# A guessed start for the first top-p search, choices moved into the graph stage, and a product turned mid-way

## Chip and metric

The kernel runs on one core of a Trainium2 chip. The metric is the device time of one launch in microseconds: 985.7 us, the median of three runs (985.6 to 989.47).

## What is computed

Two residual layers on 1354 nodes of 512 features. The first has two steps; in each an adjacency A is made from features by top-p (0.9) over a softmax, and used beside the row-scaled given graph R:

```python
def _adj_from_feats(Xa, W1, W2, W3):
    logits = (Xa @ W1) @ W2 @ (Xa @ W3).T
    # keep the largest entries of each row until their softmax sums to 0.9; softmax over those
...
h = relu(layernorm(x))
R = (adj + I) / rowsum(adj + I)
Xf, Xa, Z = h, h, 0
for s in range(2):
    A = _adj_from_feats(Xa, W1, W2, W3)
    Xf, Xa = R @ Xf, A @ Xa
    Z = Z + Xf @ U1s[s] + Xa @ U2s[s]
x = x + layernorm(h + Z) * gamma + beta
x = x + (1e-8 * ones) @ normalised((adj + adj.T) / 2 + I) @ relu(layernorm(x))   # adjacency with dinv on both sides
```

## The kernel before

Rows lie in 11 tiles of 128 (the last has 74). The first logits are made tile by tile: TensorE multiplies, VectorE takes the row maximum, ScalarE the exponential, with two banks in turn. Then comes the graph stage: for each tile TensorE turns a panel of adj, multiplies it with the features (33 matmuls), turns the previous product and multiplies it with U1 (a tile of g), while VectorE makes low parts (`rg1_step`) and, between them, searches the top-p threshold of all rows by 5 evaluations of 11 tiles: three halvings and two interpolations in mass. After the search, for each tile `choose` zeroes what lies above the threshold's upper end, takes the next eight candidates and flags rows that are still short; `weigh` reads the joined flag, runs more rounds if it is set, and leaves the weights, which TensorE turns and multiplies with the features in the weights stage. The second logits and a second search follow, with five tiles evaluated by ScalarE, then the last products.

Of the kernel before, what the change touches and what calls it, by code (L numbers as in the profile page):

```python
# [20 lines left out]

# [1 line left out]

# [6 lines left out]
I32 = mybir.dt.int32  # L32
# [8 lines left out]
LAYER_EPS = 1e-5  # L41


HALVINGS = (3, 3)

ACT_TILES = 5
AIMS = ((3.0, 3.0), (4.4, 2.7, 4.1, 3.1))

ROUNDS = (1, 2)
MORE_ROUNDS = 2  # L50
# [3 lines left out]
def gnn_kernel(nc, x, adj, w1, w2, w3, u1_0, u1_1, u2_0, u2_1, gamma, beta, out):  # L54
# [10 lines left out]
    FLOOR = (1 - TOP_P) * 0.999 / N  # L65

    CEILING = 1.001


    BT = 512 // P  # L70
# [14 lines left out]
    with ctx:  # L85
# [3 lines left out]
        def sem(name):  # L89
            return ctx.enter_context(nc.semaphore(name))  # L90
# [38 lines left out]
        sums, squares = pairs[:, 12:14], pairs[:, 14:16]  # L129
        act_scratch = small[:, 3:4]  # L130
        eps_column = small[:, 2:3]
        turn = sb("turn", [P, 32], BF16)
        turned_flags = sb("turned_flags", [P, 32], BF16)

        S, T, lo, hi, m_lo, m_hi, t_try, m_try, nmax, rD, rowsum, colsum, rR, dinv = (
            state[:, k * NT:(k + 1) * NT] for k in range(14))
# [5 lines left out]

        minus_try, sign_sum = colsum, nmax
        reach = m_lo
        up, down = mask[:, 0:NT], mask[:, NT:2 * NT]

        def Et(i):
# [227 lines left out]
        try_made = sem("try_made")  # L375
        act_scratched = sem("act_scratched")
        act_evaluated = sem("act_evaluated")


        def uses(i):  # L380
# [372 lines left out]
        def _(act):  # L753
# [147 lines left out]

            row_sum(0)
            panel_high_part(0)
            for i in range(NT):
                if i + 1 < NT:
                    row_sum(i + 1)
                    panel_high_part(i + 1)
                if i >= 1:
                    t_high_part(NT + i - 1)
                act.wait_ge(rR_made, i + 1)  # L910
                product_out(i, rR)
                if i >= 1:
                    g_high_part(i - 1)
# [57 lines left out]

            scratched = [0]
            share = NT - ACT_TILES
            for r in range(HALVINGS[1] + len(AIMS[1])):
                act.wait_ge(try_made, r + 1)
                for k in range(ACT_TILES):
                    for i, n in V_AFTER.items():
                        if n // share == r and V_SLOT[i] == k:
                            v_high_part(i)
                    act_evaluate(NT - ACT_TILES + k)  # L980

                act.wait_ge(act_scratched, scratched[0])
                nc.scalar.copy(act_scratch, act_scratch).then_inc(act_evaluated, 1)
# [105 lines left out]
        def _(dve):  # L1089
# [104 lines left out]
            def row_max(s, i):  # L1194
                dve.wait_ge(logits_made, NT * s + i + 1)
                R = rows(i)
                nc.vector.tensor_reduce(nmax[0:R, i:i + 1], BIG[i % 2][0:R, 0:N], AX.X, ALU.max,  # L1197
                                        negate=True).then_inc(max_made, 1)

            for i in range(NT):  # L1200
                row_max(0, i)
# [13 lines left out]
            def column_sum(i):  # L1215


                dve.wait_ge(panel_high, i + 1)
                c = BIG[i % 2][:, 0:NW].rearrange("p (k c) -> p k c", c=P)[:, :, 0:rows(i)]
                if i == 0:  # L1220
                    link(nc.vector.tensor_reduce(colsum, c, AX.X, ALU.add))
                else:
                    link(nc.vector.tensor_reduce(up_f, c, AX.X, ALU.add))
                    link(nc.vector.tensor_tensor(colsum, colsum, up_f, ALU.add))

            def row_scale(i):
                dve.wait_ge(row_summed, i + 1)
# [90 lines left out]
                link(nc.vector.tensor_tensor(t_try, t_try, m_try, ALU.mult))  # L1318
                link(nc.vector.tensor_tensor(t_try, t_try, hi, ALU.add))

            def search(s, between):

                dve.wait_ge(exp_made, NT * (s + 1))
                nc.vector.tensor_scalar(lo, S, FLOOR, None, ALU.mult)
                nc.vector.memset(hi, CEILING)
                nc.vector.tensor_scalar(T, S, TOP_P, None, ALU.mult)
                nc.vector.tensor_copy(m_lo, S)
                link(nc.vector.memset(m_hi, 0.0))
                n = 0
                for r in range(HALVINGS[s] + len(AIMS[s])):  # L1330
                    if r < HALVINGS[s]:
                        halve()
                    else:
                        interpolate(AIMS[s][r - HALVINGS[s]])
                    if s:

                        nc.vector.tensor_scalar(minus_try, t_try, -1.0, None, ALU.mult).then_inc(try_made, 1)  # L1337
                    for i in range(NT - ACT_TILES * s):
                        evaluate(i)
                        between(n)  # L1340
                        n += 1
                    if s:


                        dve.wait_ge(act_evaluated, r + 1)
                        a = slice(NT - ACT_TILES, NT)
                        link(nc.vector.scalar_tensor_tensor(out=sign_sum[:, a], in0=sign_sum[:, a], scalar=float(N),
                                                            in1=t_try[:, a], op0=ALU.add, op1=ALU.mult))
                        link(nc.vector.scalar_tensor_tensor(out=m_try[:, a], in0=sign_sum[:, a], scalar=0.5,
                                                            in1=m_try[:, a], op0=ALU.mult, op1=ALU.add))  # L1350
                    narrow()


            freed = [0]
# [57 lines left out]
            def weigh(s, i):  # L1412

                R = rows(i)
                dve.wait_ge(flags_joined, NT * s + i + 1)
                link(nc.vector.tensor_scalar(flag[0:1, 1:2], flag_sum(NT * s + i), 1.0, None, ALU.min))
                short = dve.value_load(flag[0:1, 1:2].bitcast(I32), min_val=0, max_val=2 ** 30)
                with dve.If(short > 0):
                    nc.vector.tensor_copy(cum[0:R, 0:1], reach[0:R, i:i + 1])
                    dve.drain()  # L1420
                    with dve.Fori(0, MORE_ROUNDS):
                        round_of_eight(i, drained)

                    nc.vector.memset(turn[:, :], 0.0)
                    dve.drain()
                    nc.vector.tensor_tensor(turn[0:R, 0:1], cum[0:R, 0:1], T[0:R, i:i + 1], ALU.is_lt)
                    dve.drain()
                    nc.vector.transpose(turned_flags[:, :], turn[:, :])
                    dve.drain()
                    nc.vector.tensor_reduce(small[:, 1:2], turned_flags[:, :], AX.X, ALU.max)  # L1430
                    dve.drain()
                    counts = [dve.value_load(small[q:q + 1, 1:2].bitcast(I32), min_val=0, max_val=2 ** 30)
                              for q in range(0, P, 32)]
                    for q in range(4):
                        with dve.If(counts[q] > 0):
                            with dve.Fori(0, ALL_ROUNDS):
                                round_of_eight(i, drained)
                            dve.drain()
                        dve.drain()
                reciprocal = nc.vector.reciprocal(rD[0:R, i:i + 1], rD[0:R, i:i + 1])  # L1440
                if s == 0:
                    link(reciprocal)
                else:
                    reciprocal.then_inc(taken, 1)
                nc.vector.tensor_tensor(Et(i), Et(i), xs(i), ALU.subtract).then_inc(weights_made, 1)  # L1445


            row_scale(0)
            column_sum(0)
            panel_low_part(0)  # L1450
            every0 = HALVINGS[0] + len(AIMS[0])
            first_left = -(-NT * (HALVINGS[0] + len(AIMS[0])) // every0)

            def between0(n):
                if n % every0 == 0 and n // every0 < NT:
                    rg1_step(n // every0)

            search(0, between0)


            for i in range(first_left, NT):
                rg1_step(i)
            choose(0, 0)
            rg1_step(NT)
            weigh(0, 0)
            choose(0, 1)
            panel_low_part(NT)
            weigh(0, 1)
            choose(0, 2)
            rg1_step(NT + 1)  # L1470
            link(nc.vector.tensor_tensor(rowsum, colsum, rowsum, ALU.add))
            link(nc.vector.tensor_scalar(rowsum, rowsum, 0.5, None, ALU.mult))
# [41 lines left out]
                    if n == after:  # L1514
                        rg2_step(i)

            search(1, between1)

            choose(1, 0)
            rg2_step(6)  # L1520
# [82 lines left out]
        def _(pe):  # L1603
# [164 lines left out]
            for i in range(NT):  # L1768
                if i + 1 < NT:
                    panel_of_adj(i + 1)  # L1770
                if i >= 1:
                    if i >= 2:
                        pe.wait_ge(g_low, i - 1)
                    turn_product(NT + i - 1, i - 1)
                pe.wait_ge(panel_high, i + 1)
                pe.wait_ge(panel_low, i + 1)
                if i >= 1:
                    pe.wait_ge(product_read, i)
                graph_product(i, i % 2, XA, ACC[0]).then_inc(product_made, 1)
                if i == 1:  # L1780
                    pe.wait_ge(u1_low, 2)
                if i >= 1:
                    g_tile(i - 1)
# [8 lines left out]
                else:  # L1792
                    pe.wait_ge(t_low, 2 * NT + i)

            join_flags(0)
            panel_of_weights(NT)
            g_tile(NT - 1)
            join_flags(1)


            for i in range(NT):
# [188 lines left out]
```

## Time and profile before

| | |
|---|---|
| median of three runs | 985.7 us |
| the profiled execution | 984.58 us, span 982.8 us |
| PE busy | 830.5 us (85%) |
| DVE busy | 625.1 us (64%) |
| ACT busy | 370.6 us (38%) |
| graph products, L1718 with XA | 1452 matmuls, 358.9 us |
| next eight, L1365 and L1375 | 33 each, 1571 and 1561 ns |
| DVE busy from 123.7 to 249.0 us | 107.45 us of 125.3 |
| PE busy from 123.7 to 249.0 us | 118.59 us of 125.3 |
| PE busy from 271.0 to 326.0 us | 41.10 us of 55.0 |

PE is TensorE, DVE VectorE, ACT ScalarE. Busy time is a share of the whole span; who sets the time in a stage is seen from who waits for whom in that stage. "Idle before" in brackets is the time in which the engine waited ahead of an instruction, with the instruction that ended it.

### The profile page before, as it was taken

To read this page: it belongs to the slowest core of one execution; us is meant where nothing else is said; L and a number is where in the kernel's file an instruction comes from. 1 tells how busy PE (TensorE), PEld (TensorE's weight loads), DVE (VectorE), ACT (ScalarE), POOL (GpSimd) and SP (SyncE) were. 2 spreads that over 40 slices of the span, in tenths; PEclk is the share of its full clock that TensorE was granted. 3 is DMA by queue.
4 is the path that set the end of the run, shared out by engine and by line. 5 is a ranking of instruction groups with operands and counts; after the bars stand their busy time and mean duration, and the time that the engine had idled before them with its cause. 6 is when DMAs were issued, how large, how long until landed. Compare 5 with 4: busy or idle time off the path is not lost.

```text
span 982.8 us, 10432 instructions
## 1 busy us (share of the span) xinstructions
PE 830.5 (85%) x3735; PEld 661.3 (67%) x3735; DVE 625.1 (64%) x1168; ACT 370.6 (38%) x559; POOL 141.0 (14%) x189
## 2 busy tenths in 40 slices
PE   2866999998768888978899898988888769999996
PEld 2655787877447767756666676666666557877884
DVE  6465988889688787237786869888983215441000
ACT  4555223232112221245897880135555443321000
POOL 2300010000000000000000000015556540002332
PEclk9877999999979998989999999999888879999999
DMA  8912564644111110357355655301115145516773
GB/s 280 301 34 85 219 253 164 233 161 161 65 44 34 44 44 25 105 179 229 99 195 195 227 203 215 128 2 55 65 56 185 48 120 170 159 45 230 267 253 124
DMA packets 73659, 140.08 MB, mean 143 GB/s; under 512 B 6512, under 2 KB 42580, under 8 KB 69364
## 3 DMA queue, kind: packets, MB, share of 16 engines
q1 hardware_dynamic: 73588, 139.26, 41.4%
q8 instruction: 30, 0.49, 0.2%
q14 instruction: 41, 0.34, 0.1%
HBM read 92.43 MB, written 46.80 MB: 142 GB/s over the span
## 4 chain that ended last, share of the span: by engine, by line
PE 37%; DVE 30%; ACT 17%; DMA 7%; issue 5%; POOL 2%; DVEq 1%; SPq 1%; POOLq 0%; ACTq 0%
PE ACC L1718 20%; ACT X L968 10%; DVE X L1283 5%; DVE X L1375 4%; DVE cand L1365 4%; PE ACC L1736 3%; DMA out_dram<-STG 3%; PE BIG L1690 2%; DVE X L1393 2%; PE ACC L1636 2%; PE BIG L1702 2%; DMA E<-in_adj_dram 2%; DVE E L1445 2%; DVE PAN L1212 2%; PE BIG L1653 2%
## 5 line engine op out<-in xcount | busy, mean ns | idle before, releaser
L1718 PE MATMUL ACC<-XA,PAN 128*128 128x512 f32 (+3 forms) x1452 | 358.9, 407 | 26.5 <-issue 11.5
L1718 PEld LDWEIGHTS ACC<-XA,PAN 128*128 128x128 f32 (+3 forms) x1452 | 275.9, 192 | 96.5 <-issue 16.2
L1283 DVE SCALAR_TENSOR_TENSOR X<-E,state 128x1354 bf16<-128x1354 f32 (+1 forms) x97 | 153.7, 1631 | 0.2
L968 ACT ACTIVATE X<-E,state 128x1354 bf16<-128x1354 f32 (+1 forms) x70 | 98.8, 1417 | 14.0 <-DVE state L1337 14.0
L1718 PE MATMUL ACC<-XB,PAN 128*128 128x512 f32 (+3 forms) x363 | 83.2, 390 | 0.4 <-DMA PAN<-panels_d 0.4
L1718 PEld LDWEIGHTS ACC<-XB,PAN 128*128 128x128 f32 (+3 forms) x363 | 66.6, 184 | 16.8 <-DMA PAN<-panels_d 1.0
L690 POOL TENSOR_TENSOR STG<-STG,AR 128x512 f32<-128x512 f32 (+1 forms) x11 | 14.1, 1281 | 431.7 <-DMA STG<-in_x_dram 429.4
L899 ACT ACTIVATE STG<-ACC,state 128x512 f32<-128x512 f32 (+1 forms) x22 | 15.2, 689 | 154.2 <-issue 87.3
L885 ACT CAST PAN<-BIG 128x1408 fp32r<-128x1408 f32 x33 | 43.9, 1329 | 77.4 <-PE BIG L1702 77.3
L1920 PE MATMUL ACC<-XB,PAN 128*128 128x512 f32 (+3 forms) x242 | 63.5, 422 | 0.0
L1828 PE MATMUL BIG<-PAN,TR 128*128 128x512 f32 (+1 forms) x216 | 54.2, 412 | 9.9 <-DVE XB L1265 3.7
L1702 PE MATMUL BIG<-ident_r,E 128*128 128x128 f32 (+3 forms) x363 | 48.6, 286 | 13.9 <-DVE E L1445 10.0
L1920 PEld LDWEIGHTS ACC<-XB,PAN 128*128 128x128 f32 (+3 forms) x242 | 49.7, 206 | 12.4 <-issue 0.2
L1828 PEld LDWEIGHTS BIG<-PAN,TR 128*128 128x128 f32 (+1 forms) x216 | 40.9, 191 | 23.0 <-issue 9.6
L1598 DVE TENSOR_TENSOR STG<-ACC,STG 128x512 f32<-128x512 f32 (+1 forms) x11 | 7.6, 691 | 75.5 <-PE ACC L1718 59.7
L1702 PEld LDWEIGHTS BIG<-ident_r,E 128*128 128x128 f32 (+3 forms) x363 | 41.8, 148 | 17.5 <-DVE E L1445 10.8
L1365 DVE MAX8 cand<-X 128x8 f32<-128x1354 f32 (+1 forms) x33 | 51.9, 1571 | 1.1
L1375 DVE MATCH_REPLACE8 X<-take,X 128x1362 f32<-128x1362 f32 (+1 forms) x33 | 51.5, 1561 | 0.0
L1690 PE MATMUL BIG<-XB,Q 128*128 128x512 f32 (+1 forms) x132 | 38.5, 444 | 13.5 <-ACT E L846 9.7
L1197 DVE TENSOR_REDUCE state<-BIG 128x1 f32<-128x1354 f32 (+1 forms) x22 | 34.3, 1565 | 19.0 <-PE BIG L1690 19.0
L1690 PEld LDWEIGHTS BIG<-XB,Q 128*128 128x128 f32 (+1 forms) x132 | 28.9, 230 | 23.1 <-issue 12.4
L846 ACT ACTIVATE E<-BIG,state 128x1354 f32<-128x1354 f32 (+1 forms) x22 | 30.6, 1391 | 26.6 <-DVE state L1197 26.4
(200 smaller groups left out, 1075.4 us busy)
## 6 DMA issues: line engine op xcount, KB each, us to landing
PAN<-panels_d SPq DMA_DIRECT2D x22, 1408.0 KB, 6.3
panels_d<-PAN SPq DMA_DIRECT2D x11, 1408.0 KB, 5.7
AR<-in_adj_dram SPq DMA_DIRECT2D x10, 677.0 KB, 8.2
E<-in_adj_dram SPq DMA_DIRECT2D x10, 677.0 KB
E<-in_adj_dram SPq DMA_DIRECT2D x10, 640.0 KB
ht_d<-XB SPq DMA_DIRECT2D x22, 256.0 KB, 3.5
XB<-ht_d SPq DMA_DIRECT2D x11, 512.0 KB, 4.4
xat_d<-XB SPq DMA_DIRECT2D x11, 512.0 KB, 3.5
```

The lines of the kernel that those rows point to most:

```text
L846: nc.scalar.activation(Et(i), BIG[i % 2][0:R, 0:N], ACT.Exp, bias=nmax[0:R, i:i + 1], accum_out=S[0:R, i:i + 1]).then_inc(exp_made, 1)
L885: nc.scalar.copy(pan(p % 2, 0), BIG[p % 2][:, 0:NW]).then_inc(panel_high, 1)
L968: last = nc.scalar.activation(X[0:R, N + 8:2 * N + 8].bitcast(BF16)[:, o:o + N], Et(i), f, bias=minus_try[0:R, i:i + 1], accum_out=out_[0: ...
L1197: nc.vector.tensor_reduce(nmax[0:R, i:i + 1], BIG[i % 2][0:R, 0:N], AX.X, ALU.max, negate=True).then_inc(max_made, 1)
L1283: nc.vector.scalar_tensor_tensor(out=scratch(len(evaluated))[0:R, :], in0=Et(i), scalar=t_try[0:R, i:i + 1], in1=Et(i), op0=ALU.is_gt, op1 ...
L1365: sync(nc.vector.max(cand[0:R, :], xs(i)))
L1375: replaced = nc.vector.match_replace(xs(i, pad=True), take[0:R, :], xs(i, pad=True), 0.0)
L1690: last = nc.tensor.matmul(BIG[i % 2][0:R, a:b], Q[:, i * P:i * P + R], keys(half, a, b), start=(half == 0), stop=(half == 1))
L1702: last = nc.tensor.matmul(BIG[p % 2][0:c, k * P:k * P + R], src[:, k * P:k * P + c], ident[0:R, 0:R], is_transpose=True, start=(k % BT == ...
L1718: last = nc.tensor.matmul(acc[0:R, :], pan(slot, ph)[0:c, k * P:k * P + R], nat(rhs, rh, k), start=(m == 0), stop=(m == n - 1))
L1828: last = nc.tensor.matmul(v_bank(i, j), tr(i % 2, th, k)[:, 0:R], u2(j, uh, k), start=(m == 0), stop=(m == 3 * KB - 1))
L1920: nc.tensor.matmul(ACC[i % 2][0:R, :], pan(p % 2, 0)[0:c, k * P:k * P + R], nat(XB, rh, k), start=(m == 0), stop=False)
```

## The change

The first search no longer halves. A sample of 256 logits of each row gives mean and variance (`bn_stats`, `bn_aggr`); from these, the row's sum and a square root on ScalarE it makes a guess of the threshold. Two more evaluations interpolate in the logarithm (the float's bits as an integer) of the mass above the threshold's complement. So there are 3 evaluations of 11 tiles. The steps of the graph stage still come after every fifth evaluation; steps 7 to 10 come after the search, with the first three `choose` and the first two `weigh` between them. In TensorE's order the product of the tile before is turned after 6 of the 11 blocks of the current product, and the first two flags are joined within that step. The second search is the same as before, written apart.

```diff
-HALVINGS = (3, 3)
+HALVINGS = 3
...
-AIMS = ((3.0, 3.0), (4.4, 2.7, 4.1, 3.1))
+AIMS = ((2.0, 3.0), (4.4, 2.7, 4.1, 3.1))
+SAMPLE = 256
+LN2 = 0.6931471805599453
+OCTAVE = 2.0 ** 23
+BIAS = 127 * OCTAVE
+SLOPE = 0.7
+MARGIN = 0.2 * OCTAVE
...
+        spreads = state[:, 4 * NT:6 * NT]
+        x_try, beyond, tail = dinv, turn_f[:, 0:NT], turned_flags_f[:, 0:NT]
...
             row_sum(0)
             panel_high_part(0)
+            act.wait_ge(spread_in, 1)
+            nc.scalar.activation(spreads, spreads, ACT.Sqrt).then_inc(spread_out, 1)
...
+                if s == 0:
+                    nc.vector.bn_stats(take[0:R, 0:6], BIG[i % 2][0:R, 0:SAMPLE]).then_inc(sampled, 1)
                 nc.vector.tensor_reduce(nmax[0:R, i:i + 1], BIG[i % 2][0:R, 0:N], AX.X, ALU.max,
                                         negate=True).then_inc(max_made, 1)
+                if s == 0:
+                    dve.wait_ge(sampled, i + 1)
+                    link(nc.vector.bn_aggr(mean_var[0:R, 2 * i:2 * i + 2], take[0:R, 0:6]))
...
+            def guess_spreads():
+                dve.wait_ge(exp_made, NT)
+                mv = mean_var.rearrange("p (t c) -> p c t", c=2)
+                mean, var = mv[:, 0, :], mv[:, 1, :]
+                link(nc.vector.tensor_tensor(x_try, mean, nmax, ALU.add))
+                link(nc.vector.tensor_scalar(tail, S.bitcast(I32), LN2 / OCTAVE,
+                                             math.log((1 - TOP_P) / N) - 127 * LN2, ALU.mult, ALU.add))
+                link(nc.vector.scalar_tensor_tensor(out=m_try, in0=var, scalar=0.5, in1=x_try, op0=ALU.mult, op1=ALU.add))
+                link(nc.vector.tensor_tensor(tail, tail, m_try, ALU.subtract))
+                link(nc.vector.tensor_scalar(tail, tail, -2.0, 1.2, ALU.mult, ALU.max))
+                nc.vector.tensor_copy(m_hi, var)
+                nc.vector.tensor_tensor(m_lo, tail, var, ALU.mult).then_inc(spread_in, 1)
+                link(nc.vector.tensor_tensor(x_try, x_try, var, ALU.add))
+                nc.vector.tensor_scalar(T, S, TOP_P, None, ALU.mult)
+                link(nc.vector.tensor_scalar(beyond, S, 1 - TOP_P, None, ALU.mult))
+                link(nc.vector.tensor_scalar(t_try, S, FLOOR, None, ALU.mult))
+                nc.vector.tensor_copy(lo, t_try.bitcast(I32))
+                nc.vector.memset(hi, LOG_CEILING)
+                link(nc.vector.tensor_copy(tail, beyond.bitcast(I32)))
...
+            def guess():
+                dve.wait_ge(spread_out, 1)
+                link(nc.vector.scalar_tensor_tensor(out=x_try, in0=m_lo, scalar=-1.116, in1=x_try, op0=ALU.mult, op1=ALU.add))
+                link(nc.vector.scalar_tensor_tensor(out=x_try, in0=m_hi, scalar=1.113, in1=x_try, op0=ALU.mult, op1=ALU.add))
+                link(nc.vector.tensor_scalar(x_try, x_try, OCTAVE / LN2, BIAS - 0.043 * OCTAVE, ALU.mult, ALU.add))
+                link(nc.vector.scalar_tensor_tensor(out=x_try, in0=lo, scalar=MARGIN, in1=x_try, op0=ALU.add, op1=ALU.max))
+                link(nc.vector.tensor_scalar(x_try, x_try, LOG_CEILING - MARGIN, None, ALU.min))
+                link(nc.vector.tensor_tensor(m_lo, x_try, lo, ALU.subtract))
+                nc.vector.scalar_tensor_tensor(out=m_lo, in0=m_lo, scalar=-SLOPE, in1=tail, op0=ALU.mult, op1=ALU.add)
+                link(nc.vector.tensor_scalar(m_hi, x_try, -SLOPE, SLOPE * LOG_CEILING, ALU.mult, ALU.add))
+                link(nc.vector.tensor_tensor(m_hi, m_hi, tail, ALU.add))
...
+            def narrow_log():
+                dve.wait_ge(dve_own, own[0])
+                link(nc.vector.tensor_tensor(tail, S, m_try, ALU.subtract))
+                nc.vector.tensor_tensor(up, m_try, T, ALU.is_ge)
+                nc.vector.tensor_tensor(down, m_try, T, ALU.is_lt)
+                link(nc.vector.tensor_copy(tail, tail.bitcast(I32)))
+                nc.vector.copy_predicated(lo, up, x_try)
+                nc.vector.copy_predicated(m_lo, up, tail)
+                nc.vector.copy_predicated(hi, down, x_try)
+                link(nc.vector.copy_predicated(m_hi, down, tail))
...
+            def interpolate_log(aim):
+                link(nc.vector.scalar_tensor_tensor(out=tail, in0=t_try, scalar=aim, in1=beyond, op0=ALU.mult, op1=ALU.add))
+                nc.vector.tensor_copy(x_try, tail.bitcast(I32))
+                link(nc.vector.scalar_tensor_tensor(out=m_try, in0=m_hi, scalar=64.0, in1=m_lo, op0=ALU.add,
+                                                    op1=ALU.subtract))
+                nc.vector.tensor_tensor(x_try, x_try, m_lo, ALU.subtract)
+                link(nc.vector.reciprocal(m_try, m_try))
+                link(nc.vector.tensor_tensor(x_try, x_try, m_try, ALU.mult))
+                nc.vector.tensor_tensor(m_try, hi, lo, ALU.subtract)
+                link(nc.vector.tensor_scalar(x_try, x_try, CLIP, 1 - CLIP, ALU.max, ALU.min))
+                link(nc.vector.tensor_tensor(x_try, x_try, m_try, ALU.mult))
+                link(nc.vector.tensor_tensor(x_try, x_try, lo, ALU.add))
...
+            def search0(between):
+                guess()
+                n = 0
+                for r in range(1 + len(AIMS[0])):
+                    if r:
+                        interpolate_log(AIMS[0][r - 1])
+                    link(nc.vector.tensor_copy(t_try.bitcast(I32), x_try))
+                    for i in range(NT):
+                        evaluate(i)
+                        between(n)
+                        n += 1
+                    narrow_log()
+                link(nc.vector.tensor_copy(hi.bitcast(I32), hi))
...
+            guess_spreads()
             row_scale(0)
             column_sum(0)
             panel_low_part(0)
-            every0 = HALVINGS[0] + len(AIMS[0])
-            first_left = -(-NT * (HALVINGS[0] + len(AIMS[0])) // every0)
+            PER_STEP = 5
             def between0(n):
-                if n % every0 == 0 and n // every0 < NT:
-                    rg1_step(n // every0)
-            search(0, between0)
-            for i in range(first_left, NT):
-                rg1_step(i)
+                if n % PER_STEP == 0:
+                    rg1_step(n // PER_STEP)
+            search0(between0)
+            rg1_step(7)
             choose(0, 0)
+            rg1_step(8)
+            choose(0, 1)
+            rg1_step(9)
+            weigh(0, 0)
+            choose(0, 2)
+            rg1_step(10)
+            weigh(0, 1)
             rg1_step(NT)
-            weigh(0, 0)
-            choose(0, 1)
             panel_low_part(NT)
-            weigh(0, 1)
-            choose(0, 2)
             rg1_step(NT + 1)
...
             for i in range(NT):
                 if i + 1 < NT:
                     panel_of_adj(i + 1)
-                if i >= 1:
-                    if i >= 2:
-                        pe.wait_ge(g_low, i - 1)
-                    turn_product(NT + i - 1, i - 1)
                 pe.wait_ge(panel_high, i + 1)
                 pe.wait_ge(panel_low, i + 1)
                 if i >= 1:
                     pe.wait_ge(product_read, i)
-                graph_product(i, i % 2, XA, ACC[0]).then_inc(product_made, 1)
+                    graph_product(i, i % 2, XA, ACC[0], blocks=(0, NT // 2 + 1))
+                    if i == NT - 2:
+                        join_flags(0)
+                    if i >= 2:
+                        pe.wait_ge(g_low, i - 1)
+                    turn_product(NT + i - 1, i - 1)
+                graph_product(i, i % 2, XA, ACC[0], blocks=(NT // 2 + 1 if i else 0, NT)).then_inc(product_made, 1)
+                if i == NT - 2:
+                    join_flags(1)
                 if i == 1:
...
-            join_flags(0)
             panel_of_weights(NT)
             g_tile(NT - 1)
-            join_flags(1)
```

## Rows read from the trace of the kernel before

**Rows 1.** TensorE's timeline: start us, us, instructions, idle before and its end.

```profile
107.49 7.77 PE L1718 MATMUL ACC<-XA,PAN 128*128 128x512 f32 x33
...
201.28 0.66 PE L1623 MATMUL ACC<-ident_r,STG 128*128 128x128 f32 x4 [2.17 <-DVE XB L1234]
...
250.44 7.94 PE L1718 MATMUL ACC<-XA,PAN 128*74 128x512 f32 x33
...
271.08 2.61 PE L1702 MATMUL BIG<-ident_r,E 128*128 128x128 f32 x11 [4.66 <-DVE E L1445]
...
289.52 10.57 PE L1718 MATMUL ACC<-XA,PAN 128*128 128x512 f32 x33
```

**Rows 2.** The page's groups: evaluations of both searches, busy us, mean ns.

```profile
L1283 DVE SCALAR_TENSOR_TENSOR X<-E,state 128x1354 bf16<-128x1354 f32 (+1 forms) x97 | 153.7, 1631 | 0.2
```

**Rows 3.** The chain that ended last: start us, us, what.

```profile
82.07 1.58 DVE state L1197
...
292.21 1.57 DVE E L1445
```

More of the change, by code:

```diff
@@ L24 @@
+import math
 from contextlib import ExitStack
@@ L67, in gnn_kernel @@
     CEILING = 1.001
+    LOG_CEILING = BIAS + 0.001 * OCTAVE
     BT = 512 // P
@@ L131, in gnn_kernel @@
         eps_column = small[:, 2:3]
-        turn = sb("turn", [P, 32], BF16)
-        turned_flags = sb("turned_flags", [P, 32], BF16)
+        turn_f = sb("turn", [P, 16])
+        turned_flags_f = sb("turned_flags", [P, 16])
+        turn, turned_flags = turn_f[:, :].bitcast(BF16), turned_flags_f[:, :].bitcast(BF16)
         S, T, lo, hi, m_lo, m_hi, t_try, m_try, nmax, rD, rowsum, colsum, rR, dinv = (
@@ L377, in gnn_kernel @@
         act_evaluated = sem("act_evaluated")
+        sampled = sem("sampled")
+        spread_in = sem("spread_in")
+        spread_out = sem("spread_out")
         def uses(i):
@@ L973, in _ @@
             share = NT - ACT_TILES
-            for r in range(HALVINGS[1] + len(AIMS[1])):
+            for r in range(HALVINGS + len(AIMS[1])):
                 act.wait_ge(try_made, r + 1)
@@ L1222, in column_sum @@
                 else:
-                    link(nc.vector.tensor_reduce(up_f, c, AX.X, ALU.add))
-                    link(nc.vector.tensor_tensor(colsum, colsum, up_f, ALU.add))
+                    link(nc.vector.tensor_reduce(tail, c, AX.X, ALU.add))
+                    link(nc.vector.tensor_tensor(colsum, colsum, tail, ALU.add))
             def row_scale(i):
@@ L1319, in interpolate, with search1 @@
                 link(nc.vector.tensor_tensor(t_try, t_try, hi, ALU.add))
-            def search(s, between):
-                dve.wait_ge(exp_made, NT * (s + 1))
+            def search1(between):
+                dve.wait_ge(exp_made, NT * 2)
                 nc.vector.tensor_scalar(lo, S, FLOOR, None, ALU.mult)
@@ L1329, in search @@
                 n = 0
-                for r in range(HALVINGS[s] + len(AIMS[s])):
-                    if r < HALVINGS[s]:
+                for r in range(HALVINGS + len(AIMS[1])):
+                    if r < HALVINGS:
                         halve()
                     else:
[L1334 to L1338, printed above, removed]
+                        interpolate(AIMS[1][r - HALVINGS])
+                    nc.vector.tensor_scalar(minus_try, t_try, -1.0, None, ALU.mult).then_inc(try_made, 1)
+                    for i in range(NT - ACT_TILES):
                         evaluate(i)
@@ L1341, in search @@
                         n += 1
[L1342 to L1350, printed above, removed]
@@ L1351, in search @@
-                    narrow()
+                    dve.wait_ge(act_evaluated, r + 1)
+                    a = slice(NT - ACT_TILES, NT)
+                    link(nc.vector.scalar_tensor_tensor(out=sign_sum[:, a], in0=sign_sum[:, a], scalar=float(N),
+                                                        in1=t_try[:, a], op0=ALU.add, op1=ALU.mult))
+                    link(nc.vector.scalar_tensor_tensor(out=m_try[:, a], in0=sign_sum[:, a], scalar=0.5,
+                                                        in1=m_try[:, a], op0=ALU.mult, op1=ALU.add))
@@ L1422, in weigh @@
                         round_of_eight(i, drained)
-                    nc.vector.memset(turn[:, :], 0.0)
+                    nc.vector.memset(turn, 0.0)
                     dve.drain()
@@ L1427, in weigh @@
                     dve.drain()
-                    nc.vector.transpose(turned_flags[:, :], turn[:, :])
+                    nc.vector.transpose(turned_flags, turn)
                     dve.drain()
-                    nc.vector.tensor_reduce(small[:, 1:2], turned_flags[:, :], AX.X, ALU.max)
+                    nc.vector.tensor_reduce(small[:, 1:2], turned_flags, AX.X, ALU.max)
                     dve.drain()
@@ L1515, in between1 @@
                         rg2_step(i)
-            search(1, between1)
+            search1(between1)
             choose(1, 0)
```

## The prediction

> The change acts between the first logits and the second ones. In the graph stage TensorE's order is the path, and VectorE releases it. A step costs TensorE about 15.0 us of its own work, yet takes (250.44 - 107.49) / 9 = 15.9 us, because the product's turn stands ahead of the next product and waits for VectorE's low part of g, which queues behind evaluations, as for 2.17 us at 201.28 [rows 1]. Turning mid-way should give back nearly all of that, about 8 us.
>
> The larger term is the hand-over. VectorE begins its first choice only when the graph stage ends, so TensorE waits for weights, and its first product of weights starts at 289.52, 39 us after the last graph product began [rows 1]. With 22 evaluations fewer, some 35 us of VectorE [rows 2], three choices and two weighings fit between steps 7 to 10, inside TensorE's own time. Then only that product's 8 us, g's tile with 6, a wait and turn of 2, and 11 for g's last tile and two panels are left: 27 us, 12 us less. The stage behind it is paced by VectorE at 12 us a tile, and its loop, at 292.21 before, starts earlier by the same amount [rows 3]; I expect the rest simply to shift.
>
> Added: the sample statistics stand ahead of each maximum in the logits, where VectorE is in the chain [rows 3]; some 0.4 us per two tiles make 2 us. Guess and spreads, about 25 operations at 0.2 us, mostly hide under the first panels and product. Sum: -8 - 12 + 2 = -18 us.
>
> The strongest way to the other side: three evaluations leave more than eight candidates in some rows, and the branch with two more rounds (4 us each, with loads and drains some 14 us a tile) runs for two or three tiles, which gives 995 to 1005 us.
>
> I predict 967 us, with 959 to 977 as the range; faster 0.90, within half a per cent 0.04, slower 0.06.

## The result

The changed kernel takes 973.95 us (median of 4 runs, 965.61 to 975.81) against 985.65 us before; the ratio is 0.9874, with a 95% interval of 0.9843 to 0.9905. That is 11.7 us less by the medians. The profiled execution took 972.53 us, with a span of 970.7 us.

The page's busy times and groups of the changed kernel (the last line answers to [rows 2]; columns as there):

```profile
PE 828.9 (85%) x3735; PEld 661.4 (68%) x3735; DVE 597.4 (62%) x1158; ACT 371.8 (38%) x560; POOL 139.9 (14%) x189
...
L1306 DVE SCALAR_TENSOR_TENSOR X<-E,state 128x1354 bf16<-128x1354 f32 (+1 forms) x75 | 118.9, 1630 | 0.1
...
L1462 DVE MAX8 cand<-X 128x8 f32<-128x1354 f32 (+1 forms) x33 | 51.9, 1572 | 1.1
```

The evaluations fell from 97 to 75 (22 fewer, 35 us of VectorE). MAX8 still runs 33 times, so no row needed more rounds: three evaluations with the guess end close enough for the next eight candidates to suffice, as five did.

TensorE's timeline of the changed kernel, the instructions that answer to [rows 1]:

```profile
109.76 4.37 PE L1817 MATMUL ACC<-XA,PAN 128*128 128x512 f32 x18
...
228.35 4.38 PE L1817 MATMUL ACC<-XA,PAN 128*128 128x512 f32 x18
232.65 0.19 PE L1778 MATMUL BIG<-flag 128*1 128x1 f32 x2
236.52 1.12 PE L1722 MATMUL ACC<-ident_r,STG 128*128 128x128 f32 x4 [3.68 <-DVE XB L1257]
...
247.68 4.36 PE L1817 MATMUL ACC<-XA,PAN 128*74 128x512 f32 x18
...
263.25 1.37 PE L1801 MATMUL BIG<-ident_r,E 128*128 128x128 f32 x11
...
271.89 7.81 PE L1817 MATMUL ACC<-XA,PAN 128*128 128x512 f32 x33
```

The first panel of weights is turned at 263.25 with no wait, and the first product of weights starts at 271.89 instead of 289.52. The waits ahead of the turn are gone in every step but one: at 236.52 there is one of 3.68 us. The turn of the last product, which stands behind the stage, still waits 1.40 us (1.93 before).

Its chain that ended last, with a maximum of the logits (L1217) and a weighing in the stage behind the hand-over (L1542), answers to [rows 3]:

```profile
76.50 1.48 DVE state L1217
78.00 1.49 ACT E L861 x2
79.62 2.61 PE BIG L1789 x6
...
274.45 1.57 DVE E L1542
```

Stretches of TensorE's timeline in the two profiles, us:

| stretch | before | after |
|---|---|---|
| first logits matmul to first panel of adj | 33.00 | 38.63 |
| first panel to second graph product | 17.53 | 17.71 |
| second to last graph product | 142.95 | 137.92 |
| last graph product to first product of weights | 39.08 | 24.21 |
| from there to the first matmul of the second logits | 145.37 | 145.74 |
| from there to the end | 547.91 | 553.07 |

In this profile the first logits matmul happened to come 3.54 us earlier than in the one before (53.42 against 56.96), in code that the change doesn't touch; over the seven profiles of this case it lies between 53.34 and 57.40. With that the differences add up to the spans' -12.1 us.

### The profile page after: what moved, and what is told of

It is laid out like the page before. It is cut to its first block, busy times and chain, and to the rows that moved or that the text cites. A ratio compares the mean times of both kernels' runs of the same rounds, so it can differ in the third digit from the quotient of the medians.

```text
span 970.7 us, 10434 instructions
## 1 busy us (share of the span) xinstructions
PE 828.9 (85%) x3735; PEld 661.4 (68%) x3735; DVE 597.4 (62%) x1158; ACT 371.8 (38%) x560; POOL 139.9 (14%) x189
## 4 chain that ended last, share of the span: by engine, by line
PE 43%; DVE 24%; ACT 15%; DMA 9%; issue 5%; POOL 2%; SPq 1%; DVEq 1%; POOLq 0%; ACTq 0%
PE ACC L1817 21%; ACT X L986 9%; PE ACC L1835 6%; DMA out_dram<-STG 6%; DVE X L1472 3%; DVE cand L1462 3%; PE BIG L1801 3%; PE BIG L1789 3%; PE ACC L1735 2%; DVE X L1490 2%; DMA E<-in_adj_dram 2%; DVE E L1542 2%; PE BIG L1752 2%; PE BIG L1929 2%; DVE PAN L1235 1%
## 5 line engine op out<-in xcount | busy, mean ns | idle before, releaser
L1306 DVE SCALAR_TENSOR_TENSOR X<-E,state 128x1354 bf16<-128x1354 f32 (+1 forms) x75 | 118.9, 1630 | 0.1
L1490 DVE SCALAR_TENSOR_TENSOR X<-E,state 128x1354 f32<-128x1354 f32 (+1 forms) x22 | 35.7, 1625 | 9.6 <-ACT X L887 9.4
```

The costliest lines, as they stand in the source:

```text
L1306: nc.vector.scalar_tensor_tensor(out=scratch(len(evaluated))[0:R, :], in0=Et(i), scalar=t_try[0:R, i:i + 1], in1=Et(i), op0=ALU.is_gt, op1 ...
L1490: link(nc.vector.scalar_tensor_tensor(out=xs(i), in0=Et(i), scalar=hi[0:R, i:i + 1], in1=Et(i), op0=ALU.is_le, op1=ALU.mult, accum_out=sma ...
```

## The experiments

### The turn put back ahead of the product

In the changed kernel the product's turn stands ahead of the whole next product again.

```diff
+                if i >= 1:
+                    if i == NT - 2:
+                        join_flags(0)
+                    if i >= 2:
+                        pe.wait_ge(g_low, i - 1)
+                    turn_product(NT + i - 1, i - 1)
                 pe.wait_ge(panel_high, i + 1)
...
                     graph_product(i, i % 2, XA, ACC[0], blocks=(0, NT // 2 + 1))
-                    if i == NT - 2:
-                        join_flags(0)
-                    if i >= 2:
-                        pe.wait_ge(g_low, i - 1)
-                    turn_product(NT + i - 1, i - 1)
```

> The changed kernel with the product's turn put back ahead of the whole next product; the first flag is joined ahead of the turn in the last but one step. Theory (turning mid-way gives back the wait for VectorE's low part of g, and this is a gain of its own): the waits ahead of the turn come back, 0.2 to 2.5 us a step as before the change; from the second graph product to the last it takes 143 to 147 us instead of 137.9, and the kernel 5 to 8 us more than the changed one, about 980 us, 0.994 of the kernel before. Rival (the search with fewer evaluations alone unblocks the low part): the stage stays within 1 us of 137.9, and the kernel stays at 974 us, 0.988.

Measured: 984.82 us, ratio 0.9986 (0.9964 to 1.0008). From the second to the last graph product it took 260.69 - 109.71 = 150.98 us. TensorE's timeline of this kernel:

```profile
109.71 7.75 PE L1817 MATMUL ACC<-XA,PAN 128*128 128x512 f32 x33
...
175.63 0.66 PE L1722 MATMUL ACC<-ident_r,STG 128*128 128x128 f32 x4 [2.56 <-DVE XB L1257]
...
243.43 1.12 PE L1722 MATMUL ACC<-ident_r,STG 128*128 128x128 f32 x4 [7.85 <-DVE XB L1257]
...
260.69 7.94 PE L1817 MATMUL ACC<-XA,PAN 128*74 128x512 f32 x33
...
284.51 7.83 PE L1817 MATMUL ACC<-XA,PAN 128*128 128x512 f32 x33
```

The theory holds, and the size is larger than expected: without the turn mid-way the rest of the change gives nothing that can be measured. The choices between the steps delay the low part of g, and a turn ahead of the product stalls for all of it (7.85 us), where a turn mid-way has the first 6 blocks to cover 4 us of it. The early choices do keep their gain at the hand-over, which takes 284.51 - 260.69 = 23.82 us: from the second graph product to the first product of weights this kernel takes 174.80 us, 7.2 less than the 182.03 of the kernel before. The longer logits stage (38.19 us instead of 33.00; the price of the sample, below) takes most of that back.

### The choices put back behind the graph steps

Three evaluations and the turn mid-way stay.

```diff
             rg1_step(7)
-            choose(0, 0)
             rg1_step(8)
-            choose(0, 1)
             rg1_step(9)
-            weigh(0, 0)
-            choose(0, 2)
             rg1_step(10)
-            weigh(0, 1)
+            choose(0, 0)
             rg1_step(NT)
+            weigh(0, 0)
+            choose(0, 1)
             panel_low_part(NT)
+            weigh(0, 1)
+            choose(0, 2)
...
+            join_flags(0)
             panel_of_weights(NT)
             g_tile(NT - 1)
+            join_flags(1)
```

> The changed kernel with the three first choices, the two first weighings and the two joined flags put back behind step 10 of the graph stage; three evaluations and the turn mid-way stay. Theory (the gain at the hand-over comes from where the choices stand, not from the shorter search): VectorE reaches its first choice only after the last graph steps, at 250 to 256, the first product of weights starts 12 to 16 us later than the 271.89 of the changed kernel, and the kernel takes about 986 us, 0.997 to 1.003 of the kernel before. Rival (22 evaluations less are what moves the hand-over): the first product of weights stays within 4 us of 271.89, and the kernel at 974 to 978 us, 0.988 to 0.992.

Measured: 978.41 us, ratio 0.9907 (0.9875 to 0.9940). TensorE's timeline of this kernel:

```profile
110.35 4.38 PE L1817 MATMUL ACC<-XA,PAN 128*128 128x512 f32 x18
...
242.50 4.36 PE L1817 MATMUL ACC<-XA,PAN 128*74 128x512 f32 x18
...
262.97 2.61 PE L1801 MATMUL BIG<-ident_r,E 128*128 128x128 f32 x11 [4.66 <-DVE E L1542]
...
281.69 9.12 PE L1817 MATMUL ACC<-XA,PAN 128*128 128x512 f32 x33
```

The hand-over is back at 281.69 - 242.50 = 39.19 us, though VectorE still saves 22 evaluations: where the choices stand makes most of the hand-over, and the rival falls. The shorter search has a part of its own: with the turn alone and five evaluations the hand-over took 44.21 us (below), 5.0 more than here. But the expected time was too high. The graph stage came down to 242.50 - 110.35 = 132.15 us, so the choices between the steps had themselves cost 5.8 us of it; moved back, they lose 9.8 us at the first product of weights, not 12 to 16 (9.2 if one counts from the second graph product, since the stages ahead differ by 0.6 us between the two profiles). The kernels' times alone don't separate this one from the changed kernel (the intervals overlap); the places in the traces do.

### The second choice behind step 9

```diff
             rg1_step(8)
-            choose(0, 1)
             rg1_step(9)
+            choose(0, 1)
             weigh(0, 0)
...
                     if i == NT - 2:
                         join_flags(0)
+                    if i == NT - 1:
+                        join_flags(1)
...
-                if i == NT - 2:
-                    join_flags(1)
```

> The changed kernel with the second choice moved behind step 9, and the second flag joined in the middle of the last graph product. Theory (the 9.41 us in which VectorE waits at the second choice for ScalarE's last row sum hold up the low part of g in step 9 and cost TensorE the 3.68 us ahead of the turn at 236.52): that wait goes, 1 to 2 us may come back one step later, and the last graph product starts 2 to 4 us earlier than 247.68, which makes about 971 us, 0.985. Rival (the wait is covered, and TensorE would stall at the joined flags as long): the last graph product stays within 1 us of 247.68, and the kernel at 974 us, 0.988.

Measured: 973.28 us, ratio 0.9860 (0.9807 to 0.9913), not to be told from the changed kernel. TensorE's timeline:

```profile
244.04 4.37 PE L1817 MATMUL ACC<-XA,PAN 128*74 128x512 f32 x18
248.34 0.19 PE L1778 MATMUL BIG<-flag 128*1 128x1 f32 x2
252.66 1.11 PE L1722 MATMUL ACC<-ident_r,STG 128*128 128x128 f32 x4 [4.13 <-DVE XB L1257]
...
275.37 7.81 PE L1817 MATMUL ACC<-XA,PAN 128*128 128x512 f32 x33
```

The stall ahead of the turn in step 9 went, and the last graph product starts 3.6 us earlier, as the theory said (5.5 counted from the second graph product, at 111.59 here). But a stall of 4.13 us came back within that product, where 1 to 2 were expected: from the last graph product to the first product of weights it now takes 275.37 - 244.04 = 31.33 us instead of 24.21. From the second graph product to the first of weights that is 163.78 us against 162.13: the wait was moved, not removed.

### The turn alone

The kernel before with the product turned after 6 of 11 blocks, and nothing else.

```diff
-                if i >= 1:
-                    if i >= 2:
-                        pe.wait_ge(g_low, i - 1)
-                    turn_product(NT + i - 1, i - 1)
...
+                    graph_product(i, i % 2, XA, ACC[0], blocks=(0, NT // 2 + 1))
+                    if i >= 2:
+                        pe.wait_ge(g_low, i - 1)
+                    turn_product(NT + i - 1, i - 1)
```

> The kernel before with the product turned mid-way and nothing else of the change. Theory (the two gains are separate and add up): the graph stage from the second product to the last falls from 142.95 to 136 to 139 us, the hand-over stays at 39 us from the last graph product's start to the first product of weights, and the kernel takes 4 to 7 us less, about 980 us, 0.993 to 0.996. Rival (with five evaluations VectorE's search itself sets the pace, so that the turn only moves the wait): the hand-over grows by what the stage gives, and the kernel stays at 984 to 986 us, 0.999 to 1.0.

Measured: 979.27 us, ratio 0.9932 (0.9909 to 0.9955), 6.4 us less by the medians and 6.7 by the ratio. TensorE's timeline:

```profile
104.76 4.36 PE L1718 MATMUL ACC<-XA,PAN 128*128 128x512 f32 x18
...
236.05 4.36 PE L1718 MATMUL ACC<-XA,PAN 128*74 128x512 f32 x18
...
256.00 0.75 PE L1623 MATMUL ACC<-ident_r,STG 74*128 74x74 f32 x4 [6.13 <-DVE XB L1234]
...
280.26 9.12 PE L1718 MATMUL ACC<-XA,PAN 128*128 128x512 f32 x33
```

The stage falls by 11.7 us to 236.05 - 104.76 = 131.29 us, more than expected, and the hand-over grows from 39.08 to 44.21 us, because VectorE still has its last evaluations and the first choice ahead of the low part of g there (the 6.13 us at 256.00). The net of the two places, -6.5 us, agrees with the kernel's gain. Each theory has a part of it.

### The sample alone

The forecast's terms for the turn and the hand-over gave 20 us, the traces about as much, and yet the kernel gained 11.7. So the price of the sample was measured by itself, in the kernel before.

```diff
+                if s == 0:
+                    nc.vector.bn_stats(take[0:R, 0:6], BIG[i % 2][0:R, 0:256]).then_inc(sampled, 1)
                 nc.vector.tensor_reduce(nmax[0:R, i:i + 1], BIG[i % 2][0:R, 0:N], AX.X, ALU.max,
...
+                if s == 0:
+                    dve.wait_ge(sampled, i + 1)
+                    link(nc.vector.bn_aggr(mean_var[0:R, 2 * i:2 * i + 2], take[0:R, 0:6]))
```

> The kernel before with the sample's statistics (the first logits' mean and variance of 256 columns ahead of each maximum, and their aggregation) added and used by nothing; all else as before. Theory (the sample costs more than its own 0.35 us a tile, because TensorE idles longer between tiles and runs more of the logits at the lower clock, 2.60 us a tile instead of 1.41): from the first logits matmul to the first panel it takes 36.5 to 38.6 us instead of 32.3 to 33.0, at a granted clock of 0.61 to 0.66 instead of 0.74 to 0.81, and the kernel 4 to 5.5 us more, 1.004 to 1.0055 of the kernel before. Rival (the price is what the prediction took, 0.4 us per two tiles): about 35 us for that stretch, and the kernel 2 us more, 1.002; the 5 us missing from the forecast sum were then lost behind the second logits.

Measured: 989.89 us, ratio 1.0050 (1.0031 to 1.0070), 4.9 us more by the ratio. The stretch from the first logits matmul to the first panel as one window, in the kernel before (first fence), the changed kernel (second) and this one (third); the columns are the window, its length, busy us of PE, PEld, DVE, ACT and POOL with instructions, PE's granted clock, the DMA share and GB/s:

```profile
56.96:89.96 33.00, 21.48 (x67) 15.87 (x67) 21.36 (x13) 19.91 (x25) 0.00 (x0) 0.74 0.06 21
```

```profile
53.42:92.05 38.63, 23.93 (x67) 17.44 (x67) 26.30 (x36) 20.01 (x25) 0.00 (x0) 0.61 0.07 23
```

```profile
53.37:91.83 38.46, 22.89 (x67) 16.71 (x67) 26.27 (x35) 20.00 (x25) 0.00 (x0) 0.66 0.07 24
```

The theory holds: the sample alone lengthens the stretch from 33.00 to 38.46 us, and the rival's 2 us lie outside the interval. One turn of the chain of work that sets the pace of this stretch, in the kernel before (first fence) and the changed kernel (second; there the sample, `take L1216`, stands at 82.33 with 0.43 us):

```profile
79.90 2.14 PE BIG L1690 x6
...
82.07 1.58 DVE state L1197
...
83.67 1.49 ACT E L846 x2
...
85.29 1.42 PE BIG L1690 x6
```

```profile
79.62 2.61 PE BIG L1789 x6
...
82.76 1.48 DVE state L1217
...
84.26 1.49 ACT E L861 x2
...
85.89 2.52 PE BIG L1789 x6
```

Over the whole stretch the chain passes through 7 of the 11 samples (0.34 to 0.43 us each, 2.8 us together) and through the matmuls of 5 tiles, which take 11.9 us in the changed kernel (1.51, 2.61, 2.61, 2.61, 2.52) and 9.2 in the kernel before (1.51, 1.48, 2.61, 2.14, 1.42). With 2.8 and 2.7 us the two account for 5.5 of the 5.63 us by which the stretch grew. Taking the sample behind the maximum, off the chain, was not tried.

## Why the prediction was right: -18 us forecast, -11.7 measured

- **The main cause.** From the second graph product to the first product of weights the changed kernel takes 162.13 us instead of 182.03; these 19.9 us are the gain, and the sample takes 4.9 of them back; the 3 us that are then left to the measured 11.7 lie within the scatter of the stages behind (below). The kernel gains because, with the product turned mid-way, TensorE hardly waits any more for VectorE's low part of g, and because VectorE has the first choices and weighings ready when the graph stage ends. Both are needed: the change without the turn mid-way took 984.82 us (ratio 0.9986 to the kernel before, 0.9964 to 1.0008; 7.2 us less in that stretch), the change with it 973.95 (0.9874). The turn alone, in the kernel before, gave 0.9932 (6.5 us less in that stretch).
- **What was luck.** The forecast's 20 us for the turn and the hand-over met the 19.9 of the traces because two terms erred by 3 us in opposite directions. With the sample at its measured price the sum would have been -15.1 us, inside the interval of the measured gain (9.4 to 15.5 us); with the forecast's 2 us it was -18, outside it, though the time still fell inside the stated range.
- **Turning mid-way gives back about 8 us.** Right in mechanism, mis-sized both ways. The forecast took 15.0 us as TensorE's own work in a step; with the turn mid-way a step without a wait takes 14.7 (155.10 to 169.83), so that more was to be had. By itself the turn took 11.7 us from the graph stage (142.95 to 131.29 us from the second to the last graph product), and lost 5.1 of them again at the hand-over. In the changed kernel the stage gave only 5.0 (137.92 us), since the second choice, set between two steps, waits 9.41 us for ScalarE's last row sum, so that step 9's low part of g comes late and TensorE stalls 3.68 us. The chain of the changed kernel shows it in order (start us, us, what): the row sum (L887), the second choice (L1490 to L1503), the low part of g (L1257) and the turn (L1722).

```profile
228.36 0.25 ACT X L887
...
229.82 1.65 DVE X L1490 x2
...
231.75 1.58 DVE cand L1462
...
234.12 1.56 DVE X L1472 x2
...
235.70 0.16 DVE flag L1503
235.86 0.61 DVE XB L1257
...
236.52 1.12 PE ACC L1722 x4
```

  With the second choice moved behind step 9 that stall went, and one of 4.13 us came a step later; the kernel took 973.28 us, the same within its interval.
- **The hand-over becomes 27 us instead of 39.** Right in mechanism, and a little better: 24.21 us, since the last item, g's last tile and two panels, took 8.64 us (263.25 to 271.89) and not 11. With three evaluations and the turn kept, but the choices back behind the graph steps, it was 39.19 us; with the turn mid-way, five evaluations and late choices 44.21. So the 22 evaluations saved give 5.0 us by themselves, and where the choices stand gives 15.0. Net of the stall that they cause in the graph stage, the early choices brought the first product of weights 9.2 us forward, counted from the second graph product.
- **The sample costs 2 us.** This is the term that failed. Added alone to the kernel before, the sample cost 4.9 us (ratio 1.0050, 1.0031 to 1.0070). The forecast counted the instruction's own time, once for two tiles, and nothing for TensorE's clock. From the first logits matmul to the first panel of adj the changed kernel took 38.63 us instead of 33.00. The chain of work that sets this stretch passes through 7 of the 11 samples, 2.8 us together, where the forecast counted about 5; and the matmuls in it took 11.9 us instead of 9.2, because TensorE's granted clock over the stretch was 0.61 instead of 0.74. At the lower of its two levels, 1.2 GHz, the six matmuls of the last tile took 2.50 us (at 85.89 of the changed kernel, granted clock 0.50) where they take 1.41 at 2.4 GHz (at 85.29 of the kernel before, granted clock 1.00). The pace shows both parts: two tiles came every 6.26 and 6.27 us (73.36 to 79.62 to 85.89) where it had been 5.86 and 5.39 (74.04 to 79.90 to 85.29). The first difference, 0.40 us, is the forecast's: in both kernels the pair began at the lower level. The second, 0.88, is more than twice that: before the change the pair's first six matmuls had run partly at the upper level (2.14 us instead of 2.61). What made the clock fall is not shown by itself; ahead of the third tile TensorE waited 2.44 us in all five profiles with the sample and 2.11 in the two without, and the lower clock came with it. The Trainium skill, "TensorE: Matmul & The Clock Gate", section "Part 1: The HAM clock gate", gives two states of the array's clock: half when the array has been idle, full when it has been busy. The 2.50 and 1.41 us agree with it in the main; their ratio is 1.8.
- **Guess and spreads hide.** Right: from the first panel to the second graph product it took 17.71 us against 17.53, though the guess's ten operations stand ahead of the first evaluation (99.23 to 101.12).
- **The rest simply shifts.** Right up to the second logits, where from the first product of weights it took 145.74 us against 145.37. Behind them, where the code is the same, the profiled execution took 553.07 us against 547.91. The seven profiles of this case scatter there: kernels with the old search took 547.9 to 549.1 there, those with the new one 548.9 to 553.1, and single executions of one kernel differ by up to 10 us. Whether 2 or 3 us are truly lost there stays open. From the first panel of adj to the second logits the gain is 19.35 us; less the sample's 4.9 that leaves 14.5 us, which lies within the interval of the measured gain (9.4 to 15.5 us).
- **The strongest way to the other side: more rounds for some rows.** Did not happen: MAX8 ran 33 times, as before. So no run shows the price of 14 us a tile that the forecast gave it.

## What to carry to other kernels

Freeing time on an engine beside the critical one pays only when other work on which the critical engine waits moves into it, and when the order of the critical engine leaves room for that work to be late: here the shorter search and the early choices gave 7.2 us from the second graph product to the first product of weights without the turn mid-way, and 13.4 with it (175.50 to 162.13). A small operation inside a chain of engines can cost more than the time that it adds to the chain where TensorE's matmuls are part of it: here 2.8 us of samples came with 2.7 us of slower matmuls. Before moving work between steps, look at what that work itself waits for; a choice that waits for another engine stalls everything queued behind it.

## What had not been expected of the hardware

An instruction of 0.43 us on VectorE (statistics of 256 elements from a bank), run 11 times, cost 4.9 us. That is about its own time in all (4.7 us), but by chance: two tiles were in flight, the chain passed through only 7 of the 11, and the rest went with slower matmuls. TensorE's granted clock in that stretch went from 0.74 and 0.81 (two profiles without it) to between 0.61 and 0.66 (five with it), and the stretch from 32.3 to 33.0 us to between 36.5 and 38.6.
